# Loading a network's first weights and tables during the part that runs before it, into memory of their own

## The chip, the cores and the metric

The kernel runs on one core of one Trainium2 chip, in float32, as one program. The metric is the device time of one execution in microseconds (us). TensorE is called PE here, VectorE DVE, ScalarE ACT, GpSimd POOL, and SyncE (which issues every DMA of this kernel) SP, as the profile does.

## The reference

Four parts run one after the other on a batch of 4 sequences of 512 tokens with 128 channels. The first layer adds a retention block's output to a six-layer local-attention network's output, and the second layer adds a causal attention gated by a mixture of experts. The change concerns the first two only.

```
B, T, D = 4, 512, 128                         # retention: 4 heads, chunks of 64
normed = layernorm(x);  q, k, v, g = normed @ Wq, Wk, Wv, Wg
q, k = rope(q), rope(k);  state S = S * decay + k' v, chunk by chunk
retention = x + (rmsnorm(o) * silu(g)) @ Wo

DEPTH, HEADS, DIM_HEAD, WINDOW = 6, 16, 64, 32   # network, per layer:
q, k, v = split(x @ Wqkv)                       # 128 -> 3 * 1024
q = l2norm(q) * q_scale;  k = l2norm(k) * k_scale
q = q * cos * scale + rotate_half(q) * sin * scale      # k with 1 / scale
x = local_attention(q, k, v) @ Wo  (+ x)
x = x + (a * gelu(gate)) @ W2,  a, gate = layernorm(x) @ W1
```

## The kernel before

`build` (L2063) builds three parts, each an `nc.Block` of its own: `build_retention` (L799), `build_network` (L60) and `build_second_layer`. Each part opens its tiles in SBUF inside a context and closes them at its end, so the tiles of the network lie where those of the retention lay. Each engine has its own stream of instructions in a block, and they meet only by semaphores; at a block's end all engines meet in a barrier, so no engine begins the network before the last one has finished the retention. Only `state`, `x0T` and `sT` live through all parts.

In the retention, SP issues four loads of `x` and eight of weights and tables, and then has nothing to do. DVE, ACT and PE compute two layer norms (L1129 to L1145), turn the result, and then step through four tiles of 128 tokens, for all 4 sequences at once. POOL makes an identity matrix and then has two products per tile, `kst` (L940) and `sgn` (L944).

In the network, a unit of work `g` is one tile of 128 tokens of one sequence in one layer: 6 layers x 4 sequences x 4 tiles = 96 units. The order of the instructions is written out by hand in a loop over stages; `project_k`, `project_q` and `project_v` of unit `g` run beside later steps of the units `g-1` to `g-3`. Before unit 0 can run:

- SP loads `mask_f`, `rot_base`, the three thirds of `wqkv` (q, k, v), `qks`, `wo`, `w1`, `w2` and `col` (L220 to L232).
- POOL waits for `mask_f`, `rot_base` and `qks` and multiplies four tables by the layer's scales, `tables(0)` (L287), into `rot`.
- DVE sets seven constants (L666 to L673), waits for `s_const` (`mask_f` and `rot_base`) and makes `centre_w` (L676). PE and ACT begin only when `c_dve` counts these eight.
- PE waits for the k third of `wqkv` in `project_k` (L384). ACT squares the product (`squares`, L584). DVE's `rotate` (L716, L720) waits for the squares and, in the first unit of a layer, for `rot_ready`.

```
def project_k(g, f):
    if f == 1:
        if g % (B * TILES) == 0:
            pe.wait_ge(s_wk, 16 * (g // (B * TILES) + 1))
...
def rotate(g, k):
    if g % (B * TILES) == 0:
        dve.wait_ge(rot_ready, l + 1)
    dve.wait_ge(squared, g + 1)
```

For the layers 1 to 5 the loads are issued inside the loop when the last reader of the old weights is done, and `tables(l + 1)` runs in unit 2 of layer l, into the other half of `rot`.

Of the kernel before, what the change touches and what calls it, by code (L numbers as in the profile page):

```python
# [18 lines left out]
F32 = mybir.dt.float32  # L19
# [40 lines left out]
def build_network(nc, w_qkv, w_o, w_1, w_2, cols, qk_scale, rotary, win_mask, state):  # L60
# [3 lines left out]
    with ctx:  # L64
# [13 lines left out]
        mask_f = sb("mask_f", [P, 2, 2 * WIN])  # L78
        rot_base = sb("rot_base", [P, 4, TILES, DH])
        rot = sb("rot", [P, 2, 4, TILES, DH])  # L80
        qks = sb("qks", [P, DEPTH * 4, DH])
        wqkv = sb("wqkv", [P, 3 * INNER])
        wo = sb("wo", [P, PAIRS, P])
        w1 = sb("w1", [P, 2 * FF])
        w2 = sb("w2", [P, 3, P])
        col = sb("col", [P, 9])
# [35 lines left out]
        s_const = sig("s_const")  # L122
        s_wq, s_wk, s_wv = sig("s_wq"), sig("s_wk"), sig("s_wv")
        s_qks, s_wo, s_wffn = sig("s_qks"), sig("s_wo"), sig("s_wffn")
        v_moved = [sig(f"v_moved{t}") for t in range(TILES)]
        moves_of = [16 * (16 - 2 * (t == TILES - 1)) for t in range(TILES)]
        c_ident, c_dve, rot_ready = sig("c_ident"), sig("c_dve"), sig("rot_ready")
# [88 lines left out]
        with nc.Block() as block:  # L216

            @block.sync
            def _(sp):
                sp.dma_start(mask_f[:, :, :], win_mask).then_inc(s_const, 16)  # L220
                sp.dma_start(rot_base[:, :, :, :], rotary).then_inc(s_const, 16)

                def load_qkv(l, k, signal):
                    sp.dma_start(half(wqkv, k), w_qkv[l, :, INNER * k:INNER * (k + 1)]).then_inc(signal, 16)

                def load_out(l):
                    sp.dma_start(wo[:, :, :], w_o[l, :, :].rearrange("p (c n) -> p c n", n=P)).then_inc(s_wo, 16)

                def load_ffn(l):
                    sp.dma_start(w1[:, :], w_1[l, :, :]).then_inc(s_wffn, 16)  # L230
                    sp.dma_start(w2[:, :, :], w_2[l, :, :].rearrange("p (c n) -> p c n", n=P)).then_inc(s_wffn, 16)
                    sp.dma_start(col[:, :], cols[l, :, :]).then_inc(s_wffn, 16)  # L232

                load_qkv(0, 0, s_wq)
                load_qkv(0, 1, s_wk)
                load_qkv(0, 2, s_wv)
                sp.dma_start(qks[:, :, :].rearrange("p k d -> p (k d)"), qk_scale.to_broadcast([P, DEPTH * 4 * DH])).then_inc(s_qks, 16)
                load_out(0)
                load_ffn(0)

                for g in range(TILE_COUNT):
# [3 lines left out]
                    if last_of_layer:  # L245

                        sp.wait_ge(k_full, 2 * (g + 1))
                        load_qkv(l + 1, 1, s_wk)
                        sp.wait_ge(q_full, 2 * (g + 1))
                        load_qkv(l + 1, 0, s_wq)  # L250
                        sp.wait_ge(v_full, 2 * (g + 1))
                        load_qkv(l + 1, 2, s_wv)
# [13 lines left out]
                    if l > 0 and b == 0 and t == TILES - 1:  # L266

                        sp.wait_ge(wo_full, 2 * r)
                        load_out(l)
                    if l > 0 and b == 1 and t == 2:  # L270

                        sp.wait_ge(x_ffn, 2 * (r - 1))
                        load_ffn(l)

            @block.gpsimd
            def _(pool):
# [7 lines left out]
                def tables(l):

                    for k in range(4):
                        ins = nc.gpsimd.tensor_tensor(rot[:, l % 2, k, :, :], rot_base[:, k, :, :],  # L287
                                                      qks[:, 4 * l + k:4 * l + k + 1, :].to_broadcast([P, TILES, DH]), ALU.mult)
                    ins.then_inc(rot_ready, 1)

# [37 lines left out]
                tables(0)  # L328
                for g in range(TILE_COUNT + 2):
                    if tile_there(g - 1):  # L330
                        scale_qk(g - 1, 1)
                        scale_qk(g - 1, 0)
                    if tile_there(g):
                        add_terms(g, 1)
                    if tile_there(g - 2):
                        scale_p(g - 2, 0)
                        scale_p(g - 2, 1)
                    if tile_there(g):
                        add_terms(g, 0)
                        inverse_norms(g)  # L340
                        scale_qk(g, 3)
                        scale_qk(g, 2)
                    l = g // (B * TILES)
                    if g % (B * TILES) == 2 and l + 1 < DEPTH:

                        tables(l + 1)
# [455 lines left out]
def build_retention(nc, state, x0T, sT, x, w_ret, w_ro, ret_cols, g_norm, ret_rot, ret_decay, ret_diag, ret_block):  # L802
# [4 lines left out]
    with ctx:  # L807
# [110 lines left out]
        with nc.Block() as block:  # L918

            @block.sync  # L920
            def _(sp):
# [4 lines left out]
                sp.dma_start(gnw[:, :], g_norm.to_broadcast([P, 2 * P])).then_inc(c_loads.sem, 16)  # L926

            @block.gpsimd
            def _(pool):
# [15 lines left out]

                weigh(0)
# [1147 lines left out]
```

## Time and profile before

| | |
|---|---|
| median of 3 runs | 1913.39 us (1910.48 to 1913.82) |
| the profiled execution's own time | 1910.66 us |
| its span, first to last instruction | 1908.8 us, mean granted TensorE clock 0.982 |
| retention | 0 to 133.9 us |
| network | 134.2 to 1795.5 us |
| second layer | 1795.8 to 1908.8 us |
| PE / DVE / ACT / POOL busy in the span | 1773.3 / 1479.6 / 1179.6 / 1199.0 us |

The span starts with the first instruction that the profile shows; 1.9 us of the execution's own time lie around it. A busy PE is one with a matmul under way, which says nothing of its rate; a granted clock of 1.00 is 2.4 GHz and 0.50 is 1.2 GHz.

### The profile page before, as it was taken

How to read it: one execution, taken by the hardware profiler on the slowest of the kernel's cores; microseconds unless marked ns; L12 is line 12 of the kernel's file. 1: busy time of each engine (PE TensorE's matmuls, PEld its weight loads, DVE VectorE, ACT ScalarE, POOL GpSimd, SP SyncE). 2: the span in 40 equal slices, each digit the busy share in tenths (PEclk: the TensorE clock that was granted, in tenths of full speed). 3: DMA queues.
4: the chain of work that ended last, by engine and by line, in shares of the span. 5: the costliest groups of instructions: out<-in, count | busy, mean ns of one | idle time of the engine just before them, and what ended most of it. 6: DMA issues, size and time to landing. Idle time of an engine off the chain costs nothing. (4 is left out here: it accounts for less than half of the span.)

```text
span 1908.8 us, 70807 instructions
## 1 busy us (share of the span) xinstructions
PE 1773.3 (93%) x30380; PEld 1139.9 (60%) x30380; DVE 1479.6 (78%) x1676; ACT 1179.6 (62%) x2045; POOL 1199.0 (63%) x1291
## 2 busy tenths in 40 slices
PE   5867899999999999999999999999999999998689
PEld 4743566656665665665566566666656656665356
DVE  6547787887888878788887888888788887876276
ACT  4324666676667657667665766766676666665374
POOL 0108867777776777677677767777776776773000
PEclk9979999999999999999999999999999999999799
DMA  1013322332322322222323223223223222221022
GB/s 50 0 61 91 74 58 66 75 89 67 79 68 58 98 69 73 65 69 66 93 70 77 67 56 103 67 71 78 69 56 91 68 73 72 69 65 27 30 46 67
DMA packets 87379, 128.45 MB, mean 67 GB/s; under 512 B 26616, under 2 KB 32640, under 8 KB 87072
## 3 DMA queue, kind: packets, MB, share of 16 engines
q1 hardware_dynamic: 87072, 123.97, 25.8%
q8 instruction: 240, 3.93, 0.9%
q14 instruction: 67, 0.55, 0.1%
HBM read 25.24 MB, written 1.11 MB: 14 GB/s over the span
## 5 line engine op out<-in xcount | busy, mean ns | idle before, releaser
L317 POOL TENSOR_TENSOR qkn<-t 128x1024 f32<-128x1024 f32 x192 | 453.8, 2364 | 313.1 <-DVE t L720 312.5
L308 POOL TENSOR_TENSOR qkn<-qkn,rn 128x512 f32<-128x512 f32 x384 | 398.2, 1068 | 14.7 <-POOL rn L302 1.3
L444 PEld LDWEIGHTS sc_ps<-prT,v_win 64*64 64x64 f32 x12288 | 198.2, 135 | 147.8 <-issue 146.9
L584 ACT ACTIVATE sq<-qk_ps 128x1024 f32<-128x1024 f32 x192 | 196.0, 1021 | 100.4 <-PE qk_ps L384 98.6
L399 PE MATMUL ring<-ident,qkn 128*128 128x128 f32 x1536 | 242.2, 280 | 10.9 <-POOL qkn L308 10.0
L399 PEld LDWEIGHTS ring<-ident,qkn 128*128 128x128 f32 x1536 | 176.7, 141 | 124.2 <-issue 76.0
L325 POOL TENSOR_TENSOR pn<-pexp,rden 128x512 f32<-128x512 f32 x192 | 196.5, 1045 | 74.2 <-DVE rden L704 74.2
L716 DVE TENSOR_TENSOR t<-qk_ps,rot 128x1024 f32<-128x1024 f32 x192 | 229.4, 1195 | 16.9 <-POOL rot L287 8.6
L577 ACT COPY prT<-ring 128x512 f32<-128x512 f32 x192 | 111.2, 579 | 200.4 <-PE ring L428 199.9
L720 DVE TENSOR_TENSOR t<-qk_ps,rot 128x1024 f32<-128x1024 f32 x192 | 232.9, 1213 | 0.0
L730 DVE TENSOR_REDUCE sums<-sq 128x16 f32<-128x1024 f32 x192 | 232.2, 1209 | 0.0
L444 PE MATMUL sc_ps<-prT,v_win 64*64 64x32 f32 x12288 | 219.2, 221 | 4.1 <-DVE pr L692 3.4
L414 PEld LDWEIGHTS sc_ps<-kT,qT 64*32 64x32 f32 x12288 | 138.1, 105 | 107.5 <-issue 73.6
L374 PE MATMUL qk_ps<-wqkv,state 128*128 128x512 f32 x384 | 197.2, 596 | 0.0
L391 PE MATMUL ring<-wqkv,state 128*128 128x512 f32 x384 | 196.3, 593 | 0.0
L414 PE MATMUL sc_ps<-kT,qT 64*32 64x64 f32 x12288 | 170.3, 224 | 23.7 <-ACT oT L549 12.8
L384 PE MATMUL qk_ps<-wqkv,state 128*128 128x512 f32 x384 | 182.6, 598 | 10.3 <-DMA wqkv<-in_w_qkv 8.5
L683 DVE TENSOR_TENSOR sc_ps<-sc_ps,mask_f 128x1024 f32<-128x1024 f32 x96 | 118.3, 1233 | 86.2 <-PE sc_ps L414 85.4
L459 PE MATMUL ring<-oT,wo 128*128 128x256 f32 x768 | 174.7, 381 | 0.0
L549 ACT COPY oT<-sc_ps 128x512 f32<-128x512 f32 x192 | 112.9, 589 | 70.9 <-PE sc_ps L444 70.9
L459 PEld LDWEIGHTS ring<-oT,wo 128*128 128x128 f32 x768 | 143.0, 191 | 17.7
L738 DVE TENSOR_TENSOR xa<-ring,state 64x256 f32<-64x256 f32 x96 | 40.6, 423 | 136.3 <-PE ring L459 134.9
(223 smaller groups left out, 2808.8 us busy)
## 6 DMA issues: line engine op xcount, KB each, us to landing
v_win<-v_tok SPq DMA_DIRECT2D x1488, 64.0 KB
wqkv<-in_w_qkv SPq DMA_DIRECT2D x18, 512.0 KB, 3.6
spread<-gate_rows SPq DMA_DIRECT2D x32, 128.0 KB, 3.8
wo<-in_w_o SPq DMA_DIRECT2D x6, 512.0 KB, 3.8
w<-in_w SPq DMA_DIRECT2D x6, 341.0 KB, 3.3
w<-in_w SPq DMA_DIRECT2D x6, 192.0 KB, 2.9
r_xtok<-in_x SPq DMA_DIRECT2D x4, 256.0 KB, 3.7
out_x<-xo SPq DMA_DIRECT2D x4, 256.0 KB, 2.2
```

Source lines behind the costliest of these rows:

```text
L308: nc.gpsimd.tensor_tensor(by_head(quarter(qkn, f)), by_head(quarter(qkn, f)), rn[:, 8 * f:8 * (f + 1)].unsqueeze(2).to_broadcast([P, 8, DH ...
L317: nc.gpsimd.tensor_tensor(half(qkn, k), half(t1, k), half(t2, k), ALU.add).then_inc((q_added, k_added)[k], 1)
L325: nc.gpsimd.tensor_tensor(by_head(quarter(pn, f)), by_head(quarter(pe_, f)), rden[:, 8 * f:8 * (f + 1)].unsqueeze(2).to_broadcast([P, 8, D ...
L374: nc.tensor.matmul(qk_ps[:, f, :], tile_of(g), quarter(wqkv, f), start=True, stop=True).then_inc(q_full, 1)
L391: nc.tensor.matmul(ring_bank("v", g, f), tile_of(g), quarter(wqkv, 4 + f), start=True, stop=True).then_inc(v_full, 1)
L399: ins = nc.tensor.transpose(to[:, n * P:(n + 1) * P], qkn[:, c * P:(c + 1) * P], ident[:, :])
L414: ins = nc.tensor.matmul(sc_ps[WIN * q:WIN * (q + 1), par, 64 * pair:64 * (pair + 1)], qT[64 * par:64 * (par + 1), pair, WIN * q:WIN * (q ...
L444: ins = nc.tensor.matmul(sc_ps[64 * par:64 * (par + 1), part, P * pair + WIN * q:P * pair + WIN * (q + 1)], v_win[64 * part:64 * (part + 1 ...
L459: ins = nc.tensor.matmul(to[:, 0:2 * P], wo[:, c, :], oT[:, c, 2 * P * f:2 * P * (f + 1)], start=(c == 0), stop=(c == PAIRS - 1))
L716: nc.vector.tensor_tensor(by_head(half(t1, k)), by_head(of), rot[:, l % 2, 2 * k, s:s + 1, :].to_broadcast([P, HEADS, DH]), ALU.mult).then ...
L720: nc.vector.tensor_tensor(half(t2, k).rearrange("p (h s d) -> p h s d", s=2, d=DH // 2), swapped, rot[:, l % 2, 2 * k + 1, s:s + 1, :].to_ ...
L730: nc.vector.tensor_reduce(sums[:, HEADS * k:HEADS * (k + 1)], by_head(half(sq, k)), AX.X, ALU.add).then_inc(sums_ready, 1)
```

## The change

A class `NetworkWeights` now owns the tiles that the network's loads fill (`mask_f`, `rot_base`, `rot`, `qks`, `wqkv`, `wo`, `w1`, `w2`, `col`) and their semaphores. They are opened before the retention and closed after the network, so they share no memory with the retention. The first layer's loads are issued by SP at the end of its retention stream, and the first four scalings are run by POOL in the retention ahead of `weigh(0)`. The loads' order changes in one place: `qks` now goes ahead of `wqkv`. Loads and scalings of the later layers stay where they were. The network's own tiles now begin behind these.

```diff
+class NetworkWeights:
+    def __init__(self, ctx, nc, w_qkv, w_o, w_1, w_2, cols, qk_scale, rotary, win_mask):
...
+    def load_tables(self, sp):
+        sp.dma_start(self.mask_f[:, :, :], self.win_mask).then_inc(self.s_const, 16)
+        sp.dma_start(self.rot_base[:, :, :, :], self.rotary).then_inc(self.s_const, 16)
+        sp.dma_start(self.qks[:, :, :].rearrange("p k d -> p (k d)"), self.qk_scale.to_broadcast([P, DEPTH * 4 * DH])).then_inc(self.s_qks, 16)
+    def load_qkv(self, sp, l, k):
...
+    def scale_rotary(self, nc, l):
+        for k in range(4):
+            ins = nc.gpsimd.tensor_tensor(self.rot[:, l % 2, k, :, :], self.rot_base[:, k, :, :],
+                                          self.qks[:, 4 * l + k:4 * l + k + 1, :].to_broadcast([P, TILES, DH]), ALU.mult)
+        ins.then_inc(self.rot_ready, 1)
...
@@ build_network, sync @@
-                sp.dma_start(mask_f[:, :, :], win_mask).then_inc(s_const, 16)
-                sp.dma_start(rot_base[:, :, :, :], rotary).then_inc(s_const, 16)
...
-                load_qkv(0, 0, s_wq)
-                load_qkv(0, 1, s_wk)
-                load_qkv(0, 2, s_wv)
-                sp.dma_start(qks[:, :, :].rearrange("p k d -> p (k d)"), qk_scale.to_broadcast([P, DEPTH * 4 * DH])).then_inc(s_qks, 16)
-                load_out(0)
-                load_ffn(0)
@@ build_network, gpsimd @@
-                pool.wait_ge(s_const, 32)
-                pool.wait_ge(s_qks, 16)
...
-                tables(0)
@@ build_retention, sync @@
                 sp.dma_start(gnw[:, :], g_norm.to_broadcast([P, 2 * P])).then_inc(c_loads.sem, 16)
+                weights.load_tables(sp)
+                for k in range(3):
+                    weights.load_qkv(sp, 0, k)
+                weights.load_out(sp, 0)
+                weights.load_ffn(sp, 0)
@@ build_retention, gpsimd @@
+                pool.wait_ge(weights.s_const, 32)
+                pool.wait_ge(weights.s_qks, 16)
+                weights.scale_rotary(nc, 0)
                 weigh(0)
@@ build @@
-        build_retention(nc, state=state, x0T=x0T, sT=sT, x=x, **retention)
-        build_network(nc, state=state, **network)
+        with ExitStack() as ctx:
+            weights = NetworkWeights(ctx, nc, **network)
+            build_retention(nc, weights, state=state, x0T=x0T, sT=sT, x=x, **retention)
+            build_network(nc, weights, state=state)
```

SP's stream of before, from the last of the retention's loads to the network's first move of `v`. The two branches in the middle are the end of the one block and the start of the other:

```order
L925 DMA rblock<-in_ret_block 128x256
L926 DMA gnw<-in_g_norm 128x256
L918 UNCONDITIONAL_BRANCH
L218 UNCONDITIONAL_BRANCH [waits barrier_Pool_Activation_PE_DVE_SP_release]
L220 DMA mask_f<-in_win_mask 128x128
L221 DMA rot_base<-in_rotary 128x1024
L224 DMA wqkv<-in_w_qkv 128x1024 x3
L237 DMA qks<-in_qk_scale 128x1536
L227 DMA wo<-in_w_o 128x1024
L230 DMA w<-in_w 128x682
L231 DMA w<-in_w 128x384
L232 DMA col<-in_cols 128x9
```

The same place of the change (its lines are those of the changed file):

```order
L934 DMA gnw<-in_g_norm 128x256
L86 DMA mask_f<-in_win_mask 128x128
L87 DMA rot_base<-in_rotary 128x1024
L88 DMA qks<-in_qk_scale 128x1536
L91 DMA wqkv<-in_w_qkv 128x1024 x3
L94 DMA wo<-in_w_o 128x1024
L97 DMA w<-in_w 128x682
L98 DMA w<-in_w 128x384
L99 DMA col<-in_cols 128x9
L926 UNCONDITIONAL_BRANCH
L258 UNCONDITIONAL_BRANCH [waits barrier_Pool_Activation_PE_DVE_SP_release]
L281 DMA v_win<-v_tok 32x512 [waits v_copied]
```

All ten loads moved from behind the barrier to ahead of it; `qks` passed the three of `wqkv`.

POOL's stream of before, from its first product of the retention to the network's first sum `qkn` (the backward branch is the loop over the tiles):

```order
L940 TENSOR_TENSOR kst<-rqk,rdec 128x512 [waits r_upd,r_rot,r_loads]
L944 TENSOR_TENSOR sgn<-sg,gnw 128x1024 [waits r_o,r_sg]
...
L918 UNCONDITIONAL_BRANCH
L275 UNCONDITIONAL_BRANCH [waits barrier_Pool_Activation_PE_DVE_SP_gather]
L277 MEMSET ident 128x128
L279 AFFINE_SELECT ident<-ident 128x128 [waits c_ident]
L287 TENSOR_TENSOR rot<-rot_base,qks 128x256 [waits s_qks,s_const]
L287 TENSOR_TENSOR rot<-rot_base,qks 128x256 x3
L317 TENSOR_TENSOR qkn<-t 128x1024 [waits k_rot]
```

The same places of the change:

```order
L104 TENSOR_TENSOR rot<-rot_base,qks 128x256 [waits s_qks,s_const,r_loads]
L104 TENSOR_TENSOR rot<-rot_base,qks 128x256 x3
L953 TENSOR_TENSOR kst<-rqk,rdec 128x512 [waits r_upd,r_rot]
L957 TENSOR_TENSOR sgn<-sg,gnw 128x1024 [waits r_o,r_sg]
...
L926 UNCONDITIONAL_BRANCH
L294 UNCONDITIONAL_BRANCH [waits barrier_Pool_Activation_PE_DVE_SP_gather]
L296 MEMSET ident 128x128
L298 AFFINE_SELECT ident<-ident 128x128 [waits c_ident]
L326 TENSOR_TENSOR qkn<-t 128x1024 [waits k_rot]
```

The four scalings now stand ahead of `kst`, with the waits for `s_const` and `s_qks`, and the network's first sum follows the identity at once.

## Rows read from the trace of the kernel before

**Rows 1.** The profile page's first line, and the whole network's steady stretch (windows).

```profile
span 1908.8 us, 70807 instructions
...
180.00:1795.00 1615.00, 1557.16 (x29000) 984.35 (x28999) 1298.25 (x1393) 1044.50 (x1820) 1152.45 (x1243) 0.99 0.28 70
```

**Rows 2.** Timeline around the network's start: start us, us, engine, line, idle before.

```profile
132.53 1.41 DVE L1200 TENSOR_TENSOR sT<-pd,state 64x512 f32<-64x512 f32 x2 [6.51 <-PE pd L1040]
134.24 0.33 SPq L220 DMA_DIRECT2D mask_f<-in_win_mask  x1
...
135.51 0.06 DVE L673 MEMSET low_col<- 128x1 f32 x1
...
138.34 0.23 DVE L676 TENSOR_SCALAR centre_w<-ident 128x128 f32<-128x128 f32 x1 [2.77 <-DMA rot_base<-in_rotary]
...
141.03 3.47 PE L384 MATMUL qk_ps<-wqkv,state 128*128 128x512 f32 x4 [8.53 <-DMA wqkv<-in_w_qkv]
...
144.34 2.77 POOL L287 TENSOR_TENSOR rot<-rot_base,qks 128x256 f32<-128x256 f32 x4 [9.46 <-DMA qks<-in_qk_scale]
144.59 1.02 ACT L584 ACTIVATE sq<-qk_ps 128x1024 f32<-128x1024 f32 x1 [9.07 <-PE qk_ps L384]
...
145.19 1.88 PE L374 MATMUL qk_ps<-wqkv,state 128*128 128x512 f32 x4
...
147.10 1.02 ACT L584 ACTIVATE sq<-qk_ps 128x1024 f32<-128x1024 f32 x1 [1.01 <-PE qk_ps L374]
147.21 1.22 DVE L716 TENSOR_TENSOR t<-qk_ps,rot 128x1024 f32<-128x1024 f32 x1 [8.64 <-POOL rot L287]
...
150.61 1.21 DVE L716 TENSOR_TENSOR t<-qk_ps,rot 128x1024 f32<-128x1024 f32 x1
```

**Rows 3.** Timeline of the retention's first 40 us, same columns.

```profile
4.55 1.94 PE L954 MATMUL pa<-r_ident,r_xtok 128*128 128x128 f32 x8 [4.55 <-DMA r_xtok<-in_x]
...
6.26 0.43 SPq L926 DMA_DIRECT2D gnw<-in_g_norm  x1
...
13.81 2.35 DVE L1145 TENSOR_TENSOR r_xn<-r_xc,r_rstd 128x1024 f32<-128x1024 f32 x2
...
17.53 1.23 DVE L1138 TENSOR_TENSOR r_xc<-r_xn,r_mean 128x1024 f32<-128x1024 f32 x1
...
31.25 0.55 DVE L1152 TENSOR_SCALAR nrc<-nrT,rcol 128x512 f32<-128x512 f32 x1 [4.97 <-ACT nrT L1074]
...
32.05 3.35 PE L982 MATMUL pa<-wr,nrc 128*128 128x256 f32 x8 [3.53 <-DVE nrc L1152]
...
39.08 0.69 DVE L1169 TENSOR_TENSOR qcr<-rqk,rdec 128x512 f32<-128x512 f32 x1
...
39.19 1.72 POOL L940 TENSOR_TENSOR kst<-rqk,rdec 128x512 f32<-128x512 f32 x1 [37.72 <-issue]
```

**Rows 4.** DMA issues up to 200 us: KB, median us from issue to landing.

```profile
qks<-in_qk_scale SPq DMA_DIRECT2D x1, 768.0 KB, 7.7
...
gnw<-in_g_norm SPq DMA_DIRECT2D x1, 128.0 KB, 4.6
```

**Rows 5.** Windows: stretch, PE, PEld, DVE, ACT, POOL busy, PE clock, DMA share, GB/s.

```profile
12.00:20.00 8.00, 3.68 (x16) 3.28 (x16) 7.83 (x11) 1.95 (x6) 0.00 (x0) 1.00 0.00 0
...
126.00:134.20 8.20, 5.75 (x12) 2.73 (x12) 1.40 (x3) 1.17 (x2) 0.00 (x0) 0.50 0.00 0
134.20:141.00 6.80, 0.00 (x0) 0.01 (x1) 1.23 (x8) 1.28 (x1) 0.50 (x2) 0.50 0.81 297
141.00:144.40 3.40, 3.37 (x5) 1.56 (x6) 0.00 (x0) 0.00 (x0) 0.06 (x1) 0.55 0.99 395
```

**Rows 6.** Three lines' instructions: duration ns minimum/median/maximum, first and last start.

```profile
L743 DVE TENSOR_TENSOR xc<-xc,xsq x24: 681/1428/1548, 260.7 to 1780.9; 128x512 f32<-128x512 f32 x24
...
L940 POOL TENSOR_TENSOR kst<-rqk,rdec x4: 1718/1770/1770, 39.2 to 106.6; 128x512 f32<-128x512 f32 x4
...
L308 POOL TENSOR_TENSOR qkn<-qkn,rn x384: 1037/1044/1492, 157.1 to 1736.1; 128x512 f32<-128x512 f32 x192
```

More of the change, by code:

```diff
@@ L56, in at, with sb, sig, load_out @@
         return rnd * self.per + n + self.start
-def build_network(nc, w_qkv, w_o, w_1, w_2, cols, qk_scale, rotary, win_mask, state):
+class NetworkWeights:
+    def __init__(self, ctx, nc, w_qkv, w_o, w_1, w_2, cols, qk_scale, rotary, win_mask):
+        def sb(name, shape):
+            return ctx.enter_context(nc.sbuf_tensor(name, shape, F32))
+        def sig(name):
+            return ctx.enter_context(nc.semaphore(name))
+        self.w_qkv, self.w_o, self.w_1, self.w_2, self.cols = w_qkv, w_o, w_1, w_2, cols
+        self.qk_scale, self.rotary, self.win_mask = qk_scale, rotary, win_mask
+        self.mask_f = sb("mask_f", [P, 2, 2 * WIN])
+        self.rot_base = sb("rot_base", [P, 4, TILES, DH])
+        self.rot = sb("rot", [P, 2, 4, TILES, DH])
+        self.qks = sb("qks", [P, DEPTH * 4, DH])
+        self.wqkv = sb("wqkv", [P, 3 * INNER])
+        self.wo = sb("wo", [P, PAIRS, P])
+        self.w1 = sb("w1", [P, 2 * FF])
+        self.w2 = sb("w2", [P, 3, P])
+        self.col = sb("col", [P, 9])
+        self.s_const, self.s_qks, self.rot_ready = sig("s_const"), sig("s_qks"), sig("rot_ready")
+        self.s_wq, self.s_wk, self.s_wv = sig("s_wq"), sig("s_wk"), sig("s_wv")
+        self.s_wo, self.s_wffn = sig("s_wo"), sig("s_wffn")
+    def load_tables(self, sp):
[3 more added lines that the diff above has]
+    def load_qkv(self, sp, l, k):
+        sp.dma_start(self.wqkv[:, INNER * k:INNER * (k + 1)], self.w_qkv[l, :, INNER * k:INNER * (k + 1)]).then_inc((self.s_wq, self.s_wk, self.s_wv)[k], 16)
+    def load_out(self, sp, l):
+        sp.dma_start(self.wo[:, :, :], self.w_o[l, :, :].rearrange("p (c n) -> p c n", n=P)).then_inc(self.s_wo, 16)
+    def load_ffn(self, sp, l):
+        sp.dma_start(self.w1[:, :], self.w_1[l, :, :]).then_inc(self.s_wffn, 16)
+        sp.dma_start(self.w2[:, :, :], self.w_2[l, :, :].rearrange("p (c n) -> p c n", n=P)).then_inc(self.s_wffn, 16)
+        sp.dma_start(self.col[:, :], self.cols[l, :, :]).then_inc(self.s_wffn, 16)
+    def scale_rotary(self, nc, l):
[3 more added lines that the diff above has]
+        ins.then_inc(self.rot_ready, 1)
@@ L63, in build_network @@
+def build_network(nc, weights, state):
     ctx = ExitStack()
@@ L77, in build_network @@
         centre_w = sb("centre_w", [P, P])
[L78 to L86, printed above, removed]
         xa = sb("xa", [P, SHIFTED])
@@ L119, in build_network @@
         low_col = sb("low_col", [P, 2])
-        s_const = sig("s_const")
-        s_wq, s_wk, s_wv = sig("s_wq"), sig("s_wk"), sig("s_wv")
-        s_qks, s_wo, s_wffn = sig("s_qks"), sig("s_wo"), sig("s_wffn")
         v_moved = [sig(f"v_moved{t}") for t in range(TILES)]
         moves_of = [16 * (16 - 2 * (t == TILES - 1)) for t in range(TILES)]
-        c_ident, c_dve, rot_ready = sig("c_ident"), sig("c_dve"), sig("rot_ready")
+        c_ident, c_dve = sig("c_ident"), sig("c_dve")
+        mask_f, rot, wqkv, wo, w1, w2, col = weights.mask_f, weights.rot, weights.wqkv, weights.wo, weights.w1, weights.w2, weights.col
+        s_const, rot_ready = weights.s_const, weights.rot_ready
+        s_wq, s_wk, s_wv, s_wo, s_wffn = weights.s_wq, weights.s_wk, weights.s_wv, weights.s_wo, weights.s_wffn
         q_full, k_full, v_full = sig("q_full"), sig("k_full"), sig("v_full")
@@ L280, in _ @@
                                         base=0, pattern=[[-1, P]], channel_multiplier=1).then_inc(c_ident, 1)
-                pool.wait_ge(s_const, 32)
-                pool.wait_ge(s_qks, 16)
[L284 to L289, printed above, removed]
                 def inverse_norms(g):
@@ L344, in _ @@
                     if g % (B * TILES) == 2 and l + 1 < DEPTH:
-                        tables(l + 1)
+                        weights.scale_rotary(nc, l + 1)
             @block.tensor
```

20 lines of the change are left out of this document (6 added, 14 removed).

## The prediction

> **What bounds the kernel now.** I read the timeline first, since this change touches two short stretches and not the steady work. The network itself is not changed: from 180 us on PE is busy 1557 of 1615 us [rows 1], and each of its 96 units waits for the one before. So the only question is when its first unit gets going, and whether the retention ahead of it takes longer. I looked for anything in the network's start that is fixed in time and would eat a shift; it has only its own semaphores and its loads. A microsecond won ahead of the first unit should therefore be a microsecond at the end.
>
> At the boundary, DVE ends the retention at 132.53 + 1.41 = 133.94 us, and SP issues its first load at 134.24 [rows 2]. Then nearly everything is still. The reader is to see three waits in the brackets [rows 2]: PE's first projection of k begins at 141.03 after 8.53 us, released by the DMA of `wqkv`; POOL's four scalings begin at 144.34 after 9.46 us, released by `qks`; DVE's first rotation begins at 147.21 after 8.64 us, released by POOL. The last to end is DVE's, and all that follows hangs on it: 144.34 + 2.77 = 147.11, and DVE starts 0.1 us later. PE's wait for `wqkv` ended first but would be the next in line: k's squares were ready at 144.59 + 1.02 = 145.61, so DVE lost only 1.6 us to `qks` and POOL that it had not lost already to `wqkv`.
>
> **The start of the network, after.** With the ten loads and the scalings gone, what is late next is DVE's chain of constants. The last memset ends at 135.51 + 0.06 = 135.57. `centre_w` no longer waits for `rot_base` (it started at 138.34) and takes 0.23, so it ends at 135.85. PE waits for it; from DVE's `nrc` (31.25 + 0.55 = 31.80) to PE's start at 32.05 such a release took 0.25 [rows 3]. PE starts at 136.1 in place of 141.03, 4.9 us earlier. From PE's start to ACT's squares it was 144.59 - 141.03 = 3.56, plus 1.02 for the squares and some 0.05 to DVE: the first rotation begins at 140.7 in place of 147.21. That is **-6.5 us**.
>
> Whether what follows keeps up: DVE asks for the squares of q 150.61 - 147.21 = 3.4 us after its first rotation, so at 144.1. They were ready 147.10 + 1.02 - 141.03 = 7.1 us after PE's start, so at 143.2. The margin is 0.9 us. It hangs on PE's clock. The granted clock was 0.50 (1.2 GHz) from 126 to 141 us and still 0.55 as a mean up to 144.4, with PE busy 3.37 of these 3.4 us; in the 8.2 us before the boundary PE had been busy 5.75 us and stayed at 0.50 [rows 5]. Four rows of 512 columns took 3.47 us at the low level (L384) and 1.88 at the high one (L374) [rows 2]. If the clock rises as early as at 136.1, k is done 3.47 - 1.88 = 1.6 us sooner, and -6.5 becomes -8.1. If it stays low through v's first half and q, their products take 1.7 + 3.5 us, PE has q at 136.1 + 3.5 + 1.7 + 3.5 = 144.8, its squares at 145.9, and DVE waits 1.8 us. I take **+0.3**, near the row of before, where the clock rose as soon as k was done.
>
> **The loads in the retention.** SP issues `gnw` at 6.26 and then has no work in the retention [rows 3], so ten more issues cost SP nothing. They stand behind all the retention's own loads, and `gnw` landed 4.6 us after its issue, at 10.9 [rows 4]; the first engine asks for these loads at 31.25 (`nrc`) [rows 3], so even if the new ones share the DMA engines with them there are 20 us of cover. `mask_f`, `rot_base` and `qks` are 64 + 512 + 768 KB = 1.38 MB. At the 297 to 395 GB/s of the network's start [rows 5] they take 3.5 to 4.6 us behind `gnw`: landed at about 14.5 to 15.5. The other 2.6 MB are in by some 23 us and nobody asks for them before 136.
>
> **The scalings in the retention.** POOL waits for `qks` and then runs four scalings, 2.77 us together and so 0.69 each [rows 2], from about 14.5 to 18. Its next task, `kst`, started at 39.19, released by DVE [rows 3]. So 21 us of cover on POOL itself; without that cover the price is 2.8 us. But the trace shows another price. `kst` has 128x512 elements and takes 1770 ns, where L308 with as many takes 1044 in the median; it starts at 39.19, while DVE's `qcr` (both operands in SBUF) runs from 39.08 to 39.77 [rows 3, 6]. The other way round, DVE's L743, also with both operands in SBUF, takes 681 ns at its best and 1428 in the median of 24, beside a busy POOL [rows 6]: 0.75 us more, about one short POOL instruction. So a DVE product of two SBUF tiles and a POOL product hold each other up. From 12 to 20 us DVE is busy 7.83 of 8 us [rows 5] and is the retention's path; of this 2.35 us from 13.81 and 1.23 from 17.53 are such products [rows 3]. The reductions between them have one operand.
>
> I play it through: POOL is ready at 14.5 within the first of the two `r_xn`, waits for its end, takes 0.69 while the second `r_xn` waits, waits in turn for it, and runs its other three beside a reduction and up to the product that was at 17.53, which may wait for part of one. DVE loses 0.7 to 1.5 us. The bounds are 0 (POOL hits only the reductions) and 4 x 0.69 = 2.8. I take **+1.0**. The retention ends that much later, since ACT and PE follow DVE here.
>
> The Trainium skill has this as a rule ("SBUF — State Buffer", section "Who interferes with whom"): a VectorE instruction with two SBUF inputs contends with a GpSimd instruction that reads SBUF, and the later one blocks until the earlier is done. By it the price would lie at the same place, at up to one scaling per VectorE product met; the trace agrees, with 1770 ns for 1044 on the one side and 1428 for 681 on the other. The same section says that DMAs never contend with a compute engine, which would let the loads pass for free.
>
> **Memory.** The network's tiles keep their sizes and get other addresses. No row of before ties a duration to an address; I take it at nothing. The later layers' loads and scalings are the same instructions at the same places.
>
> **The sum.** -6.5 + 0.3 + 1.0 = -5.2 us. Against the profiled execution's own time this is 1910.66 - 5.2 = 1905.5; that execution stands 2.7 us below the median of the three runs, 1913.39, from which the same sum gives 1908.2. I forecast **1907 us** between them. What a measurement of this kernel can tell from no change is about 0.2%, 3.8 us.
>
> **The rivals.**
> A. *The forecast*: the start comes 4 to 8 us earlier net. Its own range is 1904 to 1910. Chance 0.78.
> B. *The gain is eaten at its two ends.* The scalings meet a DVE product each time (+2.8) and the clock stays low until q is done (+1.8): -6.5 + 4.6 = -1.9, 1911.5 against the median. For it: L743's median is twice its minimum, and the low clock outlived 5.75 us of work before the boundary. Against it: POOL's four scalings last as long as at most three of DVE's products can meet. Chance 0.12.
> C. *PE isn't ready when the barrier opens*: its stream needs time that the DMA wait hid. PE's first row came 4.55 us into the retention and 141.03 - 134.24 = 6.8 us into the network, each time released by a DMA [rows 2, 3]. If 4.6 is a floor of its own, PE starts at 138.8 and 2.7 us of the gain go: net -2.5, 1910.9. Against it: DVE, ACT, POOL and SP all start within 0.1 us of 134.24. Chance 0.05.
> D. *`qks` lands late, and the retention waits for POOL.* This is the one that ends slower. Place: `kst` at 39.19 behind the four scalings. It costs nothing until `qks` lands later than 39.2 - 2.8 = 36.4; from there the retention is late by the difference. The scalings then meet no DVE product on the path, so it is worse than before when the delay passes 6.5 - 0.3 = 6.2 us: a landing behind 42.6. A landing at 47 gives 10.6 - 6.2 = +4.4 us, 1917.8 against the median. For that the 1.38 MB must move at 1.38 MB / (47 - 10.9) = 38 GB/s against the 297 to 395 seen. Chance 0.03; for both signs of noise I leave 0.02 more.
> That the change does nothing would need the wait in front of DVE's first rotation to be something else than loads and scalings; the brackets name them, so I count it in C.
>
> **How the numbers follow.** Of A nearly all is faster by over 0.2%, and the part between 3.8 and 4 us of gain is thin. B and C are within 0.2%. So faster 0.80, same 0.16, slower 0.04. The range takes in A and part of B and C: 1903 (the clock up early, and the profiled execution as the base) to 1911.
>
> **What the changed profile would show.** Right: SP's ten loads from about 6.7 us on; `rot` at 14 to 18 us and one to three DVE products of 1.22 us drawn out to 1.6 to 2.0; the last `sT` about 1 us later than 132.53; from the barrier 1.8 us to PE's L384 row and 6.4 us to DVE's first rotation (it was 13.0 from SP's first load). Wrong: the DVE products at their 1.22, or the end of the retention unmoved (then +1.0 is too much); a bracket of over 0.5 us before the second rotation with PE or ACT as releaser (the clock); PE's first row more than 2.5 us after the barrier (C); `kst` released by something else than DVE (D). A steady unit of the network that takes longer than before would break the forecast outright, for 0.05 us in each of 96 units are worth 4.8 us.

## The result and the profile after

The changed kernel takes 1906.74 us in the median of 6 runs (1903.39 to 1908.25), the kernel before, timed beside it, 1912.27 (1910.48 to 1913.82). The ratio is 0.9969 with a 95% interval of 0.9956 to 0.9982: 0.31% faster, between 0.18% and 0.44%. The profiled execution is the slowest of the six, 1908.25 us with a span of 1906.3, so it stands only 2.5 us below the profile of before and has to be read stage by stage.

The boundary first. These timeline rows answer to [rows 2]:

```profile
134.65 1.41 DVE L1216 TENSOR_TENSOR sT<-pd,state 64x512 f32<-64x512 f32 x2 [6.37 <-PE pd L1056]
136.45 0.17 DVE L674 MEMSET mean_w<- 128x128 f32 x1 [0.39 <-PEq L926]
...
137.76 0.23 DVE L684 TENSOR_SCALAR centre_w<-ident 128x128 f32<-128x128 f32 x1
...
138.09 3.48 PE L392 MATMUL qk_ps<-wqkv,state 128*128 128x512 f32 x4 [3.47 <-DVE centre_w L684]
...
141.66 1.02 ACT L592 ACTIVATE sq<-qk_ps 128x1024 f32<-128x1024 f32 x1 [4.03 <-PE qk_ps L392]
...
142.82 1.22 DVE L724 TENSOR_TENSOR t<-qk_ps,rot 128x1024 f32<-128x1024 f32 x1 [4.83 <-ACT sq L592]
...
146.22 1.21 DVE L724 TENSOR_TENSOR t<-qk_ps,rot 128x1024 f32<-128x1024 f32 x1
```

No bracket names a DMA or POOL's `rot` any more. PE is released by `centre_w`, ACT by PE, DVE by ACT: the chain that was to be late next. From DVE's first memset to its first rotation it is 6.37 us; before, that memset stood at 134.33 and the rotation at 147.21, 12.88 us. The second rotation, at 146.22, waits for nothing. So the network starts **6.51 us** quicker.

But the retention ends 2.12 us later (134.65 for 132.53). Its first 33 us, answering to [rows 3]:

```profile
7.93 0.43 SPq L88 DMA_DIRECT2D qks<-in_qk_scale  x1
...
14.10 2.35 DVE L1161 TENSOR_TENSOR r_xn<-r_xc,r_rstd 128x1024 f32<-128x1024 f32 x2
...
15.39 4.69 POOL L104 TENSOR_TENSOR rot<-rot_base,qks 128x256 f32<-128x256 f32 x4 [13.92 <-DMA qks<-in_qk_scale]
...
17.82 1.67 DVE L1154 TENSOR_TENSOR r_xc<-r_xn,r_mean 128x1024 f32<-128x1024 f32 x1
...
20.86 1.22 DVE L1154 TENSOR_TENSOR r_xc<-r_xn,r_mean 128x1024 f32<-128x1024 f32 x1
...
31.97 0.55 DVE L1168 TENSOR_SCALAR nrc<-nrT,rcol 128x512 f32<-128x512 f32 x1 [4.97 <-ACT nrT L1090]
...
32.77 3.75 PE L998 MATMUL pa<-wr,nrc 128*128 128x256 f32 x8 [3.17 <-DVE nrc L1168]
...
36.32 3.10 PE L998 MATMUL pc<-wr,nrc 128*128 128x256 f32 x8
...
40.26 1.79 POOL L953 TENSOR_TENSOR kst<-rqk,rdec 128x512 f32<-128x512 f32 x1 [20.17 <-DVE rqk L1183]
```

Three things add up to the 2.12 us. The first `r_xn` starts 0.29 us later. One `r_xc` takes 1.67 in place of 1.23 us while POOL's scalings run, which are themselves drawn out to 4.69 from 2.77; from `r_xn` to `nrc` it is 17.87 in place of 17.44. And from `nrc` to the last `sT` it is 102.68 in place of 101.28: the eight products into `pc` take 3.10 in place of 1.89 us. Before it was:

```profile
35.23 1.89 PE L982 MATMUL pc<-wr,nrc 128*128 128x256 f32 x8
```

The windows of the changed profile show PE's clock there and at the network's start (columns as in [rows 5]):

```profile
31.00:35.00 4.00, 2.23 (x5) 1.85 (x6) 0.55 (x1) 0.94 (x2) 0.00 (x0) 0.50 0.00 0
35.00:38.00 3.00, 3.00 (x8) 2.36 (x7) 1.44 (x2) 0.00 (x0) 0.00 (x0) 0.50 0.00 0
38.00:40.00 2.00, 2.00 (x9) 1.72 (x8) 1.97 (x2) 0.50 (x1) 0.00 (x0) 0.81 0.00 0
...
134.20:136.40 2.20, 0.41 (x1) 0.00 (x0) 1.38 (x2) 0.05 (x1) 0.05 (x1) 0.97 0.00 0
136.40:138.00 1.60, 0.00 (x0) 0.00 (x0) 1.23 (x8) 1.23 (x1) 0.45 (x2) 0.92 0.00 0
138.00:141.00 3.00, 2.91 (x4) 1.39 (x5) 0.00 (x0) 0.00 (x0) 0.00 (x0) 0.50 0.00 0
```

The clock stayed at 0.50 (1.2 GHz) for some 6 us of the projections. At the network's start it was at its high level while PE was idle, from 134.6 to 138, and low when PE began at 138.09.

The account of the two profiles, each a difference of two start times: +0.29 to `r_xn`, +0.43 to `nrc`, +1.40 to the last `sT`, 0 over the barrier, -6.51 to the first rotation, +2.49 over the rest of the network, -0.60 in the second layer. The sum is -2.50, the difference of the spans. Of these only +0.43 and -6.51 are shown to be the change's. The experiments ask where the rest is from.

### The profile page after: what moved, and what is told of

It reads as the page before. It is cut to its first block and busy times, and to the rows that moved or that the text cites. A ratio compares the mean times of both kernels' runs of the same rounds, so it can differ in the third digit from the quotient of the medians.

```text
span 1906.3 us, 70807 instructions
## 1 busy us (share of the span) xinstructions
PE 1775.2 (93%) x30380; PEld 1140.6 (60%) x30380; DVE 1477.0 (77%) x1676; ACT 1179.6 (62%) x2045; POOL 1200.0 (63%) x1291
## 5 line engine op out<-in xcount | busy, mean ns | idle before, releaser
L422 PEld LDWEIGHTS sc_ps<-kT,qT 64*32 64x32 f32 x12288 | 137.5, 105 | 109.9 <-issue 76.0
L422 PE MATMUL sc_ps<-kT,qT 64*32 64x64 f32 x12288 | 169.9, 224 | 26.0 <-ACT oT L557 12.8
```

What stands on the lines that cost most here:

```text
L422: ins = nc.tensor.matmul(sc_ps[WIN * q:WIN * (q + 1), par, 64 * pair:64 * (pair + 1)], qT[64 * par:64 * (par + 1), pair, WIN * q:WIN * (q ...
```

## The experiments

Theory: the change wins 6.5 us at the boundary, pays 0.4 us by POOL and DVE holding each other up, and all else is when PE's clock rises, which differs between executions of one kernel. (The last part turns out to hold for the retention, and for the rest of the network in part only.) Rivals: the retention's 2.1 us are the change's own; the loads, not the scalings, cost DVE time; `qks` and the scalings, not `wqkv`, were the gain.

All kernels, from their timelines, in us: *r* from the first `r_xn` to `nrc`, *s* from `nrc` to the last `sT`, *b* from DVE's first memset to its first rotation, *n* from there to the second layer. Times are medians; the last column is the ratio to the kernel before, as timed beside each kernel, with its 95% interval. The kernels were timed in four groups, each with its own times of the kernel before (medians 1912.27, 1911.18, 1911.16 and 1912.42 us), so a comparison across groups goes by the ratios.

| kernel | r | s | b | n | time | ratio |
|---|---|---|---|---|---|---|
| before | 17.44 | 101.28 | 12.88 | 1648.7 | 1912.27 | |
| before again | 17.44 | 102.27 | 12.90 | 1647.2 | 1909.97 (one run) | |
| changed | 17.87 | 102.68 | 6.37 | 1651.2 | 1906.74 | 0.9969 [0.9956, 0.9982] |
| changed again | 17.87 | 101.55 | 6.64 | 1651.6 | 1904.74 | 0.9962 [0.9948, 0.9976] |
| loads only | 17.43 | 102.24 | 7.11 | 1647.9 | 1905.48 | 0.9969 [0.9960, 0.9979] |
| tables only | 18.42 | 101.45 | 9.91 | 1647.5 | 1909.44 | 0.9995 [0.9986, 1.0005] |
| scalings last | 17.43 | 101.41 | 6.64 | 1653.8 | 1906.78 | 0.9968 [0.9956, 0.9981] |
| scalings twice | 18.31 | 102.32 | 6.31 | 1652.8 | 1910.44 (one run) | |
| PE early | 17.87 | 102.30 | 3.15 | 1648.8 | 1903.41 | 0.9958 [0.9943, 0.9973] |
| PE warm, first part | 17.88 | 99.89 | 6.64 | 1647.8 | 1903.78 | 0.9960 [0.9947, 0.9974] |
| PE warm, last tile | 17.88 | 101.32 | 6.54 | 1649.6 | 1903.97 | 0.9961 [0.9948, 0.9974] |
| all four edits | 17.43 | 101.23 | 3.14 | 1642.5 | 1900.36 (of five) | 0.9951 [0.9933, 0.9969] |
| three edits, more warming | 17.44 | 99.72 | 3.16 | 1649.1 | 1902.93 | 0.9951 [0.9933, 0.9969] |
| four edits, more warming | 17.43 | 100.05 | 3.15 | 1649.7 | 1899.52 | 0.9928 [0.9907, 0.9949] |

**The changed kernel again.** No edit.

> The changed kernel once more, unaltered, for a second profile. Theory (the retention's 2.1 us are mostly the PE clock, whose rise differs between executions): the first rotation again 6.5 us after the barrier (before: 13.0), nrc again at 31.7 to 32.1 us with one r_xc drawn out to 1.6 to 1.9, but the last sT anywhere from 133 to 135.5 according to where the clock rose after 32.7. Rival (the change delays the retention by a fixed 2.1 us): the last sT at 134.65 again within 0.2. Time 5 to 6 us below the kernel before.

*r* is the same to 0.01 us, *s* is 1.13 us shorter. The last `sT` starts at 132.89, not at 134.65. The rival of a fixed delay falls. The first rotation came 6.64 us behind the memset, 0.27 later than in the first profile, as k's product took 3.75 us in place of 3.48. The median is 6.4 us below the kernel before, a little over what was expected.

**The kernel before again.**

> The kernel before, once more, for a second profile of it. Theory: from the first r_xn to nrc 17.44 us, from the barrier to the first rotation 12.6 to 13.6 us with qks and POOL as the last to release it; from nrc to the last sT somewhere from 101 to 103 us, as in the changed kernel. Rival (the retention is longer only where the loads are early): 101.3 again and never more.

*s* is 102.27, 1 us longer than in the first profile of the same kernel, without any early load; the projections into `pa` take 3.75 and those into `pc` 2.83 us (3.35 and 1.89 before). The retention's length differs in the kernel before too. *b* is 12.90, so against this pair of second profiles the start is won by 12.90 - 6.64 = 6.26 us, against 6.51 in the first pair.

**Loads early, scalings not.**

```diff
 (gpsimd of the retention)
-                pool.wait_ge(weights.s_const, 32)
-                pool.wait_ge(weights.s_qks, 16)
-                weights.scale_rotary(nc, 0)
                 weigh(0)
 (gpsimd of the network, behind the identity)
+                pool.wait_ge(weights.s_const, 32)
+                pool.wait_ge(weights.s_qks, 16)
+                weights.scale_rotary(nc, 0)
```

> All ten loads early, the four scalings back at the head of POOL's network stream. Theory: the scalings run from 0.5 to 3.3 us after the barrier, ahead of k's squares at 6.4, so the first rotation is again 6.5 us after the barrier; no POOL product meets DVE in the retention, so both r_xc of the second pass take 1.22 and nrc is at 31.3 to 31.6; the time equals the changed kernel's or is up to 0.5 us less. Rival (moving the scalings was worth the 1.6 us between k's squares and the end of the scalings before): the first rotation 8 us or more after the barrier, and 1.5 us slower than the changed kernel.

*r* is back at 17.43: the loads cost DVE nothing. *b* is 7.11, half a microsecond more than expected, and the timeline of this kernel shows a new place for the same price:

```profile
135.91 2.77 POOL L104 TENSOR_TENSOR rot<-rot_base,qks 128x256 f32<-128x256 f32 x4
...
136.71 0.69 DVE L687 TENSOR_SCALAR centre_w<-ident 128x128 f32<-128x128 f32 x1
...
137.50 3.75 PE L395 MATMUL qk_ps<-wqkv,state 128*128 128x512 f32 x4 [3.94 <-DVE centre_w L687]
```

`centre_w` takes 0.69 us beside the scalings in place of 0.23, and PE waits for it. The time is not to be told from the changed kernel's. So moving the scalings wins at the boundary about what it costs in the retention (0.47 us of *b* against the changed kernel's second profile, where k's product also takes 3.75 us, for 0.44 of *r*); the loads are the whole gain.

**Tables and scalings early, weights not.**

```diff
 (sync of the retention)
                 weights.load_tables(sp)
-                for k in range(3):
-                    weights.load_qkv(sp, 0, k)
-                weights.load_out(sp, 0)
-                weights.load_ffn(sp, 0)
 (sync of the network, ahead of the loop: the same five lines)
```

> mask_f, rot_base, qks and the scalings early; wqkv, wo, w1, w2 and col back behind the barrier. Theory: PE waits for the k third of wqkv, which has 0.58 MB less ahead of it than before and is issued 0.9 us sooner, so PE starts 4.2 to 5.2 us after the barrier and the first rotation is 8.9 to 9.8 us after it: 2.4 to 3.3 us slower than the changed kernel, still 2 to 4 us below the kernel before. Rival (qks and POOL were the whole gain): the first rotation 6.5 us after the barrier and no loss.

PE is released by `wqkv` 6.75 us after it went idle, 4.91 us behind the memset, and *b* is 9.91, 3.54 and 3.27 us more than in the two profiles of the changed kernel, where up to 3.3 was expected. The expected gain of 2 to 4 us against the kernel before was missed: the ratio is 0.9995, 1.7 us by the medians. The stages say why. `qks` lands at 14.29, an us sooner, and POOL now meets both `r_xn` and `r_xc`: *r* is 18.42, 0.98 above the kernel before:

```profile
13.45 2.89 DVE L1161 TENSOR_TENSOR r_xn<-r_xc,r_rstd 128x1024 f32<-128x1024 f32 x2
14.29 4.01 POOL L104 TENSOR_TENSOR rot<-rot_base,qks 128x256 f32<-128x256 f32 x4 [12.82 <-DMA qks<-in_qk_scale]
...
17.71 1.67 DVE L1154 TENSOR_TENSOR r_xc<-r_xn,r_mean 128x1024 f32<-128x1024 f32 x1
```

The two `r_xn` take 2.89 in place of 2.35 us and `r_xc` 1.67 in place of 1.23: 0.54 + 0.44 = 0.98. 2.97 won at the boundary less 0.98 is 2.0 us, of which the times show no more than 1.7.

**Scalings behind POOL's last product.**

```diff
-                pool.wait_ge(weights.s_const, 32)
-                pool.wait_ge(weights.s_qks, 16)
-                weights.scale_rotary(nc, 0)
                 weigh(0)
                 with pool.Fori(1, TILES) as t:
                     weigh(t)
+                (the three lines)
```

> The changed kernel with the four scalings behind POOL's last product of the retention. Theory (a POOL product and a DVE product of two SBUF tiles hold each other up): nrc at 31.3 to 31.6 us, r_xc at 1.22, the scalings at about 113 us with up to one DVE product there drawn out; the time 0 to 0.5 us below the changed kernel. Rival (the loads slow DVE in the retention, not the scalings): r_xc still drawn out and nrc at 31.97.

*r* is 17.43 with all loads issued as in the changed kernel, and both `r_xc` take 1.23:

```profile
17.52 1.23 DVE L1154 TENSOR_TENSOR r_xc<-r_xn,r_mean 128x1024 f32<-128x1024 f32 x1
```

It is the scalings that cost the 0.44 us. They now run from 110.76 in their 2.77 us, and the one DVE product that they meet there, `at<-pa,rdiag` at 112.85 with one operand in PSUM, takes 1.23 us as the next one without them does (1.22). The median doesn't show it (1906.78): 0.4 us is below what these runs can tell.

**Scalings twice.** Four more into the other half of `rot`, which layer 1 overwrites.

> The changed kernel with four more scalings behind the first four, into the half of rot that layer 1 overwrites later. Theory (each POOL product that meets a DVE product of two SBUF tiles can cost DVE up to a scaling's length): from the first r_xn to nrc it was 17.44 us without early scalings and 17.87 with four; with eight, of which the last four meet the second r_xc at about 20.5 us, 18.2 to 18.6. Rival (the 0.44 us is the price of POOL's first product alone, or of the loads): 17.87 again.

*r* is 18.31, 0.87 above the kernel before: twice 0.44. The second `r_xc`, untouched in the changed kernel, is now drawn out as the first is (duration ns minimum/median/maximum):

```profile
L1161 DVE TENSOR_TENSOR r_xc<-r_xtok,r_mean x2: 1226/1226/1226, 6.3 to 8.9; 128x1024 f32<-128x1024 f32 x2
L1161 DVE TENSOR_TENSOR r_xc<-r_xn,r_mean x2: 1665/1668/1671, 17.4 to 20.5; 128x1024 f32<-128x1024 f32 x2
```

**PE doesn't wait for DVE's constants.**

```diff
 (tensor of the network)
-                pe.wait_ge(c_ident, 2)
-                pe.wait_ge(c_dve, 8)
 (transpose_qk)
+                    if g == 0 and f == 3:
+                        pe.wait_ge(c_ident, 2)
+                        pe.wait_ge(c_dve, 8)
```

> The changed kernel with PE's wait for DVE's eight constants moved from the head of its network stream to its first transpose. Theory (what is late next at the network's start is DVE's chain of constants, then k's product and its squares): PE starts 0.3 to 0.6 us after the barrier in place of 1.7, the first rotation 4.8 to 5.2 us after it in place of 6.5, and the time falls by about 1.5 us. Rival (PE needs its own time after the barrier): PE still starts 1.5 us or more after it.

PE starts within 0.05 us of the other engines' first instructions behind the barrier, so the rival that it needs its own time falls. *b* is 3.15, not 4.8: the product finds the high clock. Timeline, then windows of this kernel:

```profile
135.95 1.96 PE L389 MATMUL qk_ps<-wqkv,state 128*128 128x512 f32 x4 [1.77 <-PEq L926]
...
139.16 1.23 DVE L724 TENSOR_TENSOR t<-qk_ps,rot 128x1024 f32<-128x1024 f32 x1 [1.61 <-ACT sq L592]
```

```profile
134.00:135.90 1.90, 0.18 (x1) 0.00 (x0) 1.38 (x2) 0.00 (x0) 0.00 (x0) 1.00 0.00 0
135.90:138.00 2.10, 2.05 (x5) 1.06 (x6) 1.24 (x8) 1.28 (x1) 0.50 (x2) 1.00 0.00 0
138.00:141.00 3.00, 3.00 (x8) 1.14 (x6) 1.84 (x2) 1.98 (x3) 0.00 (x0) 1.00 0.00 0
```

As in the changed kernel, the clock rose at about the end of the retention's last product. There it fell again before PE began, after 3.47 us of idle time; here PE is idle for 1.77 us and the clock stays high. The stage is 3.22 us shorter: 1.70 for the earlier start and 1.52 for k's product, 1.96 in place of 3.48 us. By the times it is less sure: the ratios are 0.9958 against 0.9969 and 0.9962 of the changed kernel, 0.8 to 2.1 us, with intervals that overlap.

**Extra transposes in PE's idle time.** Two kernels tell the clock's part; the results of the extra transposes are not read. The first has 18 ahead of the retention's third set of transposes and 7 behind it (the diff shows the 18):

```diff
+                    if n == 2:
+                        pe.wait_ge(copied.sem, copied.at(0, 2))
+                        for i in range(18):
+                            turn(pa, xn[:, i % 8, :], i % 4)
```

> The changed kernel with 18 and 7 extra transposes, whose results nobody reads, in PE's idle time from 18 to 31 us. Theory (the retention's projections run at the low clock level, and how long they do so moves its end): the clock is at 1.00 from 32 us on, eight products of 256 columns take 1.9 us each time, and from nrc to the last sT it is 99.8 to 100.2 us, where the six profiles so far show 101.3 to 102.7: 1.3 to 2.7 us less. Rival (the spread of the retention's length is not the clock's): still 101.3 or more.

*s* is 99.89, below every profile without them, and as expected. The windows of this kernel show the clock at 1.00 from 32 us on, and the rows of the projections 1.97 and 1.89 us in place of 3.75 and 3.10:

```profile
18.00:32.00 14.00, 8.79 (x44) 7.89 (x42) 8.88 (x11) 9.53 (x18) 1.54 (x1) 0.76 0.16 59
32.00:35.00 3.00, 2.77 (x13) 2.49 (x14) 0.77 (x1) 0.00 (x0) 0.00 (x0) 1.00 0.00 0
```

```profile
32.23 1.97 PE L1005 MATMUL pa<-wr,nrc 128*128 128x256 f32 x8 [1.24 <-DVE nrc L1175]
34.03 1.89 PE L1005 MATMUL pc<-wr,nrc 128*128 128x256 f32 x8
```

So the spread of *s* is the clock's. The profiles without extra transposes say the same: in the nine of them the rows into `pa` and `pc` take 5.24 to 6.85 us together, and *s* rises with this sum each time, from 101.28 to 102.68. The times can't show it, as 0.9960 is not to be told from the changed kernel's ratios. The second has 34 extra transposes in the last tile ahead of the output's product and 8 behind it (the diff shows the 34):

```diff
+                    else:
+                        for i in range(34):
+                            turn(pa, nr[:, i % 8, :], i % 4)
                     pe.wait_ge(r_o.sem, r_o.at(t, 1))
```

> The changed kernel with 34 extra transposes while PE waits for o of the last tile and 8 after its last product, results unread. Theory (the clock falls in these waits and the network starts at the low level): L1036's eight transposes take 1.1 in place of 1.97 us, L1040 2.0 in place of 3.8, k's first product 1.9 in place of 3.5; the last sT 2.6 us sooner behind the third one (25.4 before), the first rotation 4.9 us after the barrier; 4 us less in all. Rival (the clock falls all the same, or the extra transposes delay the real ones): no gain, or up to 2 us of loss.

`o`'s transposes take 1.09 us as expected, but L1059 behind them still takes 3.59, and *b* is 6.54, not 4.9:

```profile
129.64 3.59 PE L1059 MATMUL pd<-orT,wro 128*128 128x512 f32 x4 [0.73 <-ACT orT L1124]
```

PE had idled for 2.24 us between the last extra transpose and the first real one, and by L1059 the clock was down again. The last `sT` came 24.4 us behind the third one, 1 us sooner, not 2.6. The expected 4 us in all were missed: 0.9961 is not to be told from the changed kernel's ratios.

**The edits together.**

> The changed kernel with all four edits: scalings behind POOL's last product of the retention, PE's wait moved, extra transposes in both places. Theory: 0.4 + 1.5 + 1.4 + 4 us, less what overlaps, so 5.5 to 7.5 us below the changed kernel, about 1899. Rival (the network's 96 units swallow a head start, as their own length differs by several us between executions): no more than 2 us.

One of its six executions took 3480.29 us at a granted clock of 1.00, and no profile shows why; the other five have a median of 1900.36. By the ratios, 0.9951 against the changed kernel's 0.9969 and 0.9962, this is 2.1 to 3.4 us below it, where 5.5 to 7.5 were expected, and the intervals overlap. In this profile the first projection took 3.75 us in spite of the extra transposes, and L1066 3.68: the warming caught neither. Its gain is in *b*, and in a short *n*. The last two have 22 and 11 extra transposes in the first part, the second of them 50 and 8 in the last tile too.

> Scalings behind POOL's last product, PE's wait moved, and 22 and 11 extra transposes (results unread) between 18 and 31 us, so that PE has less idle time than with 18 and 7. Theory: from the first r_xn to nrc 17.4, from nrc to the last sT 99.9, the first rotation 3.2 us after the barrier where PE meets the high clock and 4.9 where it doesn't; 1900 to 1902 us. Rival: the extra transposes delay the retention.

> The same with 50 and 8 extra transposes in the last tile of the retention too (34 left PE idle for 2.2 us, and the clock fell). Theory: L1040's four rows of 512 columns at the high clock, 2.0 in place of 3.7 us, the last sT 22.6 to 23 us behind the third one in place of 25.4, the first rotation 3.2 us after the barrier; 1897 to 1900 us. Rival: the clock falls in any case behind the eight transposes of o, and the time is that of the kernel without these.

The first gives *s* 99.72 and 1902.93 us, a little over what was expected. The second is the fastest kernel of all, 1899.52 us, 0.72% below the kernel before. Its interval (0.9907 to 0.9949) is the only one that lies below that of the changed kernel's first timing (0.9956 to 0.9982); that of the second timing (0.9948 to 0.9976) it still touches. The extra transposes of the first part missed here too, with 3.75 us for the first projection. But with PE idle for 0.49 us only ahead of `o`, the clock holds through the boundary, and the last `sT` comes 22.77 us behind the third (131.59 - 108.82):

```profile
127.75 1.09 PE L1062 MATMUL pd<-r_ident,o 128*128 128x128 f32 x8 [0.49 <-DVE o L1223]
129.57 1.98 PE L1066 MATMUL pd<-orT,wro 128*128 128x512 f32 x4 [0.73 <-ACT orT L1131]
```

```profile
126.00:131.00 5.00, 3.78 (x24) 2.59 (x23) 1.66 (x2) 1.07 (x2) 0.00 (x0) 1.00 0.00 0
131.00:138.00 7.00, 6.10 (x21) 3.10 (x20) 4.08 (x12) 2.89 (x4) 0.50 (x2) 1.00 0.00 0
```

**The network's own spread.** *n* differs by up to 11 us between kernels whose network does the same work from the first rotation on. Two profiles, layer 1, from the first reload of `wqkv` to the next: 265.9 us where only the loads are early, 270.0 in the changed kernel again. Windows, first the former, then the latter in four stretches:

```profile
375.10:641.00 265.90, 260.38 (x4888) 164.86 (x4887) 219.33 (x236) 176.16 (x308) 196.58 (x212) 1.00 0.30 74
```

```profile
373.50:518.50 145.00, 141.42 (x2713) 89.47 (x2712) 120.44 (x129) 97.75 (x172) 106.45 (x112) 1.00 0.31 79
518.50:523.50 5.00, 2.84 (x24) 1.61 (x24) 2.35 (x2) 0.64 (x2) 4.52 (x10) 0.74 0.39 94
523.50:528.50 5.00, 5.00 (x19) 2.80 (x18) 4.05 (x7) 3.88 (x7) 0.81 (x1) 0.92 0.15 36
528.50:643.50 115.00, 113.83 (x2137) 72.32 (x2137) 93.31 (x101) 74.20 (x129) 84.52 (x91) 1.00 0.27 65
```

The longer layer has a dip of the clock between 520 and 525 us; the shorter has none. But the dip is not where it starts. In both layers PE stops in the middle of L422's (L425's) products, with nothing in the trace that releases it, for 1.59 us in the shorter and 2.18 in the longer. The shorter first:

```profile
519.86 0.38 PE L425 MATMUL sc_ps<-kT,qT 64*32 64x64 f32 x18 [1.59 <-issue]
520.17 1.12 PE L479 MATMUL ring<-xsq,mean_w 128*128 128x512 f32 x2
```

```profile
518.50:520.50 2.00, 0.00 (x0) 0.00 (x0) 0.00 (x0) 0.21 (x1) 1.52 (x7) 1.00 0.36 87
...
520.66 0.38 PE L422 MATMUL sc_ps<-kT,qT 64*32 64x64 f32 x18 [2.18 <-issue]
520.97 2.07 PE L476 MATMUL ring<-xsq,mean_w 128*128 128x512 f32 x2
```

The clock was at 1.00 during the stop and low behind it: L476 takes 2.07 us, its like 1.12. From the 64 products before the stop to the next v product it is 9.33 us (516.40 to 525.73) in place of 7.09 (516.20 to 523.29). So stop and dip make 2.2 of the 4.1 us; 1.8 lie ahead of them, where the windows show 1.00 in both layers. The spread of *n* is thus the clock's in part only, and what makes PE stop stays open. The spread agrees with the times of the kernel before alone, which spread over 1908.09 to 1916.01 us in 21 executions and 1908.07 to 1919.11 in 12 others.

## Why the prediction was right, and where it was not

**The start of the network, -6.5.** Right: -6.51 in the first pair of profiles and -6.26 in the second. Its parts are as worked out: `centre_w` at once behind the memsets, PE 0.1 us behind it, 3.57 us to ACT, the first rotation released by ACT. Loads only and tables only bear out that `wqkv` was the larger share of the wait.

**The clock at the network's start, +0.3.** The term was for q's squares being late. DVE didn't wait for them in the first profile (3.40 us between the rotations) and waited 0.13 us in the second (3.53), where k's product was 0.27 us longer too: 0 and 0.4 us. What the step missed is that the clock can be high at the barrier. The prediction had a clock that is up at PE's start as a bound of its range, 1.6 us sooner; the changed kernel let it fall while PE waited for `centre_w`, and the kernel in which PE starts at once had it.

**The loads in the retention, 0.** Right: *r* is 17.43 with the ten loads and no scalings. `gnw` landed 4.6 us after its issue as before, and 5.5 in the second profile, which nobody waited for. `qks` landed 7.3 us after its issue at 7.93, so at 15.2, in the range of 14.5 to 15.5. The first `r_xn` began at 13.45 to 14.17 us in the kernels with early loads and at 13.67 and 13.81 in the two profiles of before, which lie within.

**The scalings in the retention, +1.0.** The mechanism and its place are right; the size was 0.44. The play-through failed in one step: it had POOL wait within the first `r_xn` and then make the second one wait. POOL came at 15.39, within the second, and waited out its rest; it ran on beside the reduction and met one product more, `r_xc` at 17.82, which waited 0.44 us for it and then held up POOL's last. The durations of the four scalings bear this out (ns, minimum/median/maximum): two take their 720 and two are held up, the first (1643) and the last (1708).

```profile
L104 POOL TENSOR_TENSOR rot<-rot_base,qks x4: 719/1182/1708, 15.4 to 18.4; 128x256 f32<-128x256 f32 x4
```

POOL paid 4.69 - 2.77 = 1.9 us, which its cover of 20 us hid. DVE's price was 0.44 us for one product met, 0.87 for two, and 0.98 in the tables-only kernel. There `qks` landed at 14.29, within the first `r_xn`, and the play-through came as it was written: the second `r_xn` waited, and so did `r_xc`. By the Trainium skill ("SBUF — State Buffer", "Who interferes with whom") the later of two such instructions blocks until the earlier is done. The trace agrees in both directions.

**What the sum left out.** The retention's length moves by the time at which PE's clock rises: 101.28 to 102.68 us in *s* over the nine profiles without extra transposes. The prediction had the clock as an issue of the boundary only. In the first pair of profiles it cost the changed kernel 1.4 us; the second pair has it the other way round (101.55 for 102.27). The sum also left out the spread of the rest of the network, *n*: 1648.7 and 1647.2 us in the kernel before, 1651.2 and 1651.6 in the changed one, but 1647.5 to 1653.8 in others with early loads. Whether the change costs anything there isn't shown; if it does, it is within this spread. So the forecast of 1907 met a median of 1906.74 with a sum of -5.2 for -5.5 measured, in which the scalings stand too high by 0.56: by the stages the change is worth -6.5 + 0.4 = -6.1 in the first pair and -6.3 + 0.4 + 0.1 = -5.8 in the second, and medians of several executions can't tell these from -5.2. That the time was met to 0.3 us is luck: 1907 was set between two bases 2.7 us apart, and executions of the kernel before alone lie 8 to 11 us apart at most within a group.

**The rivals.** B didn't come: both ends together ate 0.4 us in the first profile and 0.8 in the second. C is refuted by PE's start at the barrier. D is far: POOL was done at 20.1 and `kst` released by DVE.

## What to carry to other kernels

A load and a table that a later part waits for at its start can be issued by an idle queue long before, at the price of memory of its own; the gain is not the whole wait that is removed but the distance to what is late next, here the constants and the first product. Put the small POOL products that go with it where DVE waits or has no product of two SBUF tiles: here each such product met cost 0.44 to 0.54 us, and the scalings behind POOL's last product cost nothing. And behind a barrier look at what each engine truly needs first: moving one wait shortened the stage by another 3.2 us, half as much as the whole change, though only half of that was the wait and the rest the clock.

## What was not expected of the hardware

PE's granted clock at one and the same place differs between executions: eight products of 256 columns took 3.35 us in one profile of the kernel before and 3.75 in the other, the next eight 1.89 and 2.83. In the changed kernel it was at 0.97 and 0.92 while PE was idle from 134.6 to 138.0 and at 0.50 right after, when PE worked. The record of it can mislead. In the second profile of the kernel before, the windows say 1.00 where the timeline has the products at the length of the low level:

```profile
31.00:35.00 4.00, 3.09 (x7) 2.52 (x8) 0.55 (x1) 0.07 (x1) 0.00 (x0) 1.00 0.00 0
```

```profile
31.91 3.75 PE L982 MATMUL pa<-wr,nrc 128*128 128x256 f32 x8 [3.17 <-DVE nrc L1152]
```

The same eight took 1.97 us in the warmed kernel; durations are the surer sign. Unread transposes kept the clock up in the last tile where PE's idle time was 0.5 us (L1066 1.98 us), and did not where it was 2.2 (L1059 3.59 us). In the first part it held in two kernels out of four, with idle times of 1.1 to 1.5 us before the projections in all of them. And PE can stop for 1.6 to 2.2 us in the middle of a row of products with the clock at 1.00 and nothing that it is seen to wait for.
